# Softmax denominators of an attention kernel: one 1024-wide GpSimd addition per unit in place of two 512-wide ones

## The chip, the core and the metric

The kernel runs on one core of a Trainium2 chip. The metric is the device time of one execution in microseconds (us); lower is better.

## What is computed

The input x is (4, 512, 64, 32). It passes a group norm over 32 groups, and then, per image, a block of attention over the 2048 pixels with 8 heads of 64 channels; both its output and x are added up:

```python
xn = _layernorm(xp, gamma1, beta1)              # xp: (4, 64, 32, 512), group-normed
qkv = xn @ w_qkv + b_qkv
q, k, v = (to_heads(u) for u in jnp.split(qkv, 3, axis=-1))     # (4, 8, 2048, 64)
scores = jnp.einsum('bhqd,bhkd->bhqk', q, k) * scale
attn = jax.nn.softmax(scores, axis=-1)
o = jnp.einsum('bhqk,bhkd->bhqd', attn, v)
o = _layernorm(o, gamma2, beta2) @ w_out + b_out
return x + (o + xn)                             # transposed back to channels first
```

Everything is float32. To keep float32 accuracy on fast matmuls, operands are split into a high half and a remainder ("hi" and "lo").

## The kernel before

The four images are four batches, in a loop with the last one written out apart. In a batch, a prologue normalizes and projects; then the 8 heads run one after another, in pairs (`turn` lists the units of one pass of the loop over pairs, which starts at unit 4 of an even head); then an epilogue normalizes the heads' output and projects it.

A head is 32 **units**. Its 2048 queries are four tiles of W = 512 (q = 0 to 3), and each tile meets its 2048 keys in UPB = 8 units of two key blocks of 128 (j = 0 to 7). For unit u the engines do, each in its own written order and kept apart by semaphores:

- TensorE: the scores of both key blocks, transposed, into PSUM (lines 1046, 1047); then the product of probabilities and v for unit u-2 (lines 1027, 1028); two score products for the row maxima of a later tile (line 994); and in units set by tables, a part of the next head's q/k projection (`QK_PROJ`: three of every four units in units 0 to 14, four matmuls each), of the next pair's v projection (`V_PROJ`, six matmuls each), and v's transposes (`V_TURN`).
- ScalarE: two exponentials PSUM to `probs[:, u % 2]` (line 539), and their copy `ph` in the matmul's format (line 543). Before the exponentials it waits until the addition and the subtraction of unit u-2, which read the same half of `probs`, are done.
- VectorE: two reductions for the maxima (line 687), and `pl = probs - ph` (line 822). In units 3, 7, 11, 15 it first takes the q/k remainders out of PSUM (lines 668, 670).
- GpSimd: adds the unit's two blocks to the tile's denominators (`acc`, one of two accumulators by q % 2), so that `acc[p, query]` sums over key blocks. In the first unit of a tile (j = 0) one instruction adds the two blocks to each other (line 413); in the other seven there are two chained ones (lines 416 and 418), the second behind a wait for the first.

Two units into each tile (`FOLD`, u = 2, 10, 18, 26), ScalarE copies the finished output of the tile before from PSUM to `ot` (line 511), and TensorE's `fold_output` adds its high and low halves and, with `acc` as weights and a column of ones, sums the denominators over the 128 partitions (lines 1010, 1011; each matmul is float32 and shows as two records). VectorE's `take_fold` divides (lines 701, 706). The weights of later heads are split on VectorE at units 21 (line 658) and 23 (line 662).

Of the kernel before, what the change touches and what calls it, by code (L numbers as in the profile page):

```python
# [21 lines left out]
ALU = mybir.AluOpType  # L22
# [3 lines left out]
P = 128  # L26
BATCH, C, T = 4, 512, 2048
HEADS = 8
DH = C // HEADS
# [4 lines left out]
W = 512  # L34
NT = T // W
KB = T // P
UPB = KB // 2
UNITS = NT * UPB
# [7 lines left out]
BANK_MISC = 7  # L46
# [83 lines left out]
def program(nc, x, w_qkv, b_qkv, w_out, b_out, gamma1, beta1, gamma2, beta2, out):  # L130
# [9 lines left out]
    with ctx:  # L140
        def sb(name, shape, dt=F32):
            return ctx.enter_context(nc.sbuf_tensor(name, shape, dt))

        def sem(name):
            return ctx.enter_context(nc.semaphore(name))
# [18 lines left out]
        probs = sb("probs", [P, 2, 2 * W])  # L164
        with ExitStack() as shared:
            sq1 = shared.enter_context(nc.sbuf_tensor("sq1", [P, NK, W], F32))
        ph = sb("ph", [P, 2, 2 * W], F32R)
        pl = sb("pl", [P, 2, 2 * W], F32R)
        acc = sb("acc", [P, 2, W])
        wq_raw = sb("wq_raw", [P, NK, P])  # L170
        w_halves = sb("w_halves", [P, 4, NK, P], F32R)
        wv_raw = sb("wv_raw", [P, NK, P])
# [4 lines left out]
        rs = sb("rs", [P, 2, W])  # L177
# [8 lines left out]
        ones = sb("ones", [P, 1])  # L186
        zero = sb("zero", [P, 1])
# [4 lines left out]
        bn = sb("bn", [P, NK, NT, 6])  # L192
# [2 lines left out]
        gv = sb("gv", [P, NK])  # L195
        gs = sb("gs", [P, NK])
        rstd = sb("rstd", [P, KB])
        bn2 = sb("bn2", [P, KB, 6])
        mv2 = sb("mv2", [P, KB, 2])
        rs2 = sb("rs2", [P, KB])  # L200

        sq = [probs[:, :, :].rearrange("p a (k w) -> p (a k) w", w=W),
              sq1[:, :, :]]
        diag = [acc[:, 0, :], acc[:, 1, :], rs[:, 0, :], rs[:, 1, :]]
        on_st = [rs[:, 0, :], rs[:, 1, :]]
        wo_raw = vt[:, :].rearrange("p (k w) -> p k w", w=W)
        wo_h = v_hl[:, 0, :, :].rearrange("p t c -> p (t c)").rearrange("p (k w) -> p k w", w=W)
# [3 lines left out]
        ps = ctx.enter_context(nc.psum_tensor("ps", [P, 8, W], F32))  # L211
# [22 lines left out]
        row_in = [sem(f"row_in{q}") for q in range(NT)]  # L234

        s_ready, e_ready, ph_ready, pl_ready = sem("s_ready"), sem("e_ready"), sem("ph_ready"), sem("pl_ready")
        acc_step, acc_ready, pv_done = sem("acc_step"), sem("acc_ready"), sem("pv_done")

        fold_full = sem("fold_full")
        ot_ready, rden_ready, o_ready, o_out = sem("ot_ready"), sem("rden_ready"), sem("o_ready"), [sem("o_out0"), sem("o_out1")]  # L240
# [150 lines left out]
        def _(pool):  # L391
# [13 lines left out]
            def unit(slot, u):  # L405

                q, j = divmod(u, UPB)
                pool.wait_ge(e_ready, slot.units * 2 + (2 * u + 2))
                two = [probs[:, u % 2, i * W:(i + 1) * W] for i in range(2)]
                if j == 0:  # L410
                    if q > 1 or not slot.first:
                        pool.wait_ge(fold_full, slot.h * NT + (q - 1))
                    nc.gpsimd.tensor_tensor(acc[:, q % 2, :], two[0], two[1], ALU.add).then_inc(acc_ready, 1)  # L413
                else:
                    pool.wait_ge(acc_ready, slot.units + u)
                    nc.gpsimd.tensor_tensor(acc[:, q % 2, :], acc[:, q % 2, :], two[0], ALU.add).then_inc(acc_step, 1)  # L416
                    pool.wait_ge(acc_step, slot.h * (UNITS - NT) + (u - q))
                    nc.gpsimd.tensor_tensor(acc[:, q % 2, :], acc[:, q % 2, :], two[1], ALU.add).then_inc(acc_ready, 1)  # L418

            def sum_squares(b, ahead, t):  # L420

# [545 lines left out]
        def _(pe):  # L967
# [33 lines left out]
            def fold_output(slot, q):  # L1001

                pe.wait_ge(ot_ready, slot.h * NT + (q + 1))
                pe.wait_ge(acc_ready, slot.units + (q + 1) * UPB)
                for i in range(4):
                    o, w = i * (DH + 1), slice(i * P, (i + 1) * P)
                    nc.tensor.matmul(ps[:, BANK_MISC, o:o + DH], ot[:, w], fold[:, :], start=True, stop=True)  # L1010
                    last = nc.tensor.matmul(ps[:, BANK_MISC, o + DH:o + DH + 1], acc[:, q % 2, w], ones[:, :],  # L1011
                                            start=True, stop=True)
                last.then_inc(fold_full, 1)

            def probs_times_v(slot, u):
# [256 lines left out]
```

## Time and profile before

| | |
|---|---|
| time, median of 3 runs | 4282.28 us (4265.92 to 4284.35) |
| span of the profiled execution, first to last instruction | 4271.9 us |
| TensorE matmuls busy | 3792.6 us (89%) |
| VectorE busy | 3745.2 us (88%) |
| GpSimd busy | 3576.7 us (84%) |
| ScalarE busy | 2729.4 us (64%) |
| mean granted TensorE clock | 0.96 of full |

The profiled execution is known by its span; how far its whole time reaches beyond it is not recorded apart, and the median of the runs is 10.4 us above it. An instruction's duration in the profile includes any time for which it has been issued and is held up by something other than a semaphore. A busy share is thus no proof of work done. Idle time is listed with what ended it.

### The profile page before, as it was taken

To read this page: it belongs to the slowest core of one execution; us is meant where nothing else is said; L and a number is where in the kernel's file an instruction comes from. 1 tells how busy PE (TensorE), PEld (TensorE's weight loads), DVE (VectorE), ACT (ScalarE), POOL (GpSimd) and SP (SyncE) were. 2 spreads that over 40 slices of the span, in tenths; PEclk is the share of its full clock that TensorE was granted. 3 is DMA by queue.
4 is the path that set the end of the run, shared out by engine and by line. 5 is a ranking of instruction groups with operands and counts; after the bars stand their busy time and mean duration, and the time that the engine had idled before them with its cause. 6 is when DMAs were issued, how large, how long until landed. Compare 5 with 4: busy or idle time off the path is not lost.

```text
span 4271.9 us, 64146 instructions
## 1 busy us (share of the span) xinstructions
PE 3792.6 (89%) x16688; PEld 2890.0 (68%) x16688; DVE 3745.2 (88%) x4590; ACT 2729.4 (64%) x4101; POOL 3576.7 (84%) x1996
## 2 busy tenths in 40 slices
PE   5999999987799999998879999999888999999988
PEld 3676767765577777776657777777665777777656
DVE  6989899988798989898879898989878899898985
ACT  2677777765277767776537777767644776767664
POOL 4799999995489999999449999999936999999992
PEclk8999999998899999998989999999988999999998
DMA  2000000011300000001220000000122000000012
GB/s 95 20 18 21 18 20 18 16 49 68 109 20 18 20 18 22 18 16 58 77 89 20 18 21 18 20 18 16 58 91 77 21 15 22 18 21 17 16 57 69
DMA packets 173112, 151.95 MB, mean 36 GB/s; under 512 B 110736, under 2 KB 127632, under 8 KB 170640
## 3 DMA queue, kind: packets, MB, share of 16 engines
q1 hardware_dynamic: 172688, 147.15, 12.2%
q8 instruction: 163, 2.67, 0.3%
q14 instruction: 261, 2.14, 0.2%
HBM read 65.05 MB, written 48.23 MB: 27 GB/s over the span
## 4 chain that ended last, share of the span: by engine, by line
POOL 37%; issue 27%; PE 23%; DVE 8%; ACT 3%; POOLq 1%; DMA 1%; ACTq 0%; DVEq 0%; SPq 0%
POOL acc L416 27%; POOL acc L418 7%; PE ps L974 5%; PE ps L1027 2%; PE ps L994 2%; PE ps L1028 2%; PE ps L1046 2%; ACT probs L539 2%; POOL acc L413 2%; DVE nm L687 2%; PE ps L1047 2%; PE ps L1010 2%; DVE pl L822 1%; PE ps L1011 1%; PE ps L1145 1%
## 5 line engine op out<-in xcount | busy, mean ns | idle before, releaser
L822 DVE TENSOR_TENSOR pl<-probs,ph 128x1024 fp32r<-128x1024 f32 x1024 | 1678.4, 1639 | 147.9 <-ACT ph L543 106.2
L416 POOL TENSOR_TENSOR acc<-acc,probs 128x512 f32<-128x512 f32 x896 | 1621.4, 1810 | 189.7 <-ACT probs L539 118.4
L539 ACT ACTIVATE probs<-ps 128x512 f32<-128x512 f32 x2048 | 1111.4, 595 | 805.2 <-POOL acc L418 495.2
L418 POOL TENSOR_TENSOR acc<-acc,probs 128x512 f32<-128x512 f32 x896 | 1508.5, 1684 | 70.3
L687 DVE TENSOR_REDUCE nm<-ps 128x1 f32<-128x512 f32 x2048 | 1312.3, 680 | 180.2 <-PE ps L994 164.3
L543 ACT ACTIVATE ph<-probs 128x1024 fp32r<-128x1024 f32 x1024 | 1086.6, 1061 | 186.7 <-PE ps L1028 166.1
L1046 PE MATMUL ps<-q_hh,k_hl 128*128 128x512 f32 x2048 | 861.7, 421 | 122.2 <-ACT probs L539 116.2
L1027 PE MATMUL ps<-ph,v_hl 128*128 128x512 f32 x2048 | 831.4, 406 | 153.2 <-ACT ot L511 122.3
L1028 PE MATMUL ps<-pl,v_hl 128*128 128x512 f32 x2048 | 815.1, 398 | 0.0
L1047 PE MATMUL ps<-q_lm,k_h 128*128 128x512 f32 x2048 | 812.5, 397 | 0.0
L994 PE MATMUL ps<-k_hl,q_hh 128*128 128x512 f32 x2048 | 705.9, 416 | 53.6 <-DVE nm L687 39.2
L1027 PEld LDWEIGHTS ps<-ph,v_hl 128*128 128x128 f32 x2048 | 391.7, 191 | 312.2 <-issue 115.0
L1046 PEld LDWEIGHTS ps<-q_hh,k_hl 128*128 128x128 f32 x2048 | 392.6, 192 | 279.3 <-ACT probs L539 184.3
L994 PEld LDWEIGHTS ps<-k_hl,q_hh 128*128 128x128 f32 x2048 | 392.1, 192 | 243.8 <-DVE nm L687 169.5
L974 PE MATMUL ps<-xh,w_halves 128*128 128x512 f32 x1536 | 504.5, 398 | 28.7 <-DVE xl L863 28.7
L1028 PEld LDWEIGHTS ps<-pl,v_hl 128*128 128x128 f32 x2048 | 392.6, 192 | 76.2
L1047 PEld LDWEIGHTS ps<-q_lm,k_h 128*128 128x128 f32 x2048 | 393.3, 192 | 62.5
L974 PEld LDWEIGHTS ps<-xh,w_halves 128*128 128x128 f32 x1536 | 295.0, 193 | 97.3 <-issue 25.8
L413 POOL TENSOR_TENSOR acc<-probs 128x512 f32<-128x512 f32 x128 | 254.3, 1987 | 77.9 <-ACT probs L539 77.9
L974 PE MATMUL ps<-xl,w_halves 128*128 128x512 f32 x768 | 304.4, 396 | 0.0
L1010 PE MATMUL ps<-fold,ot 128*128 128x64 f32 x1024 | 212.0, 291 | 0.0
L424 POOL TENSOR_TENSOR probs<-probs 128x1024 f32<-128x1024 f32 x8 | 18.9, 2363 | 226.6 <-ACT probs L577 226.6
(105 smaller groups left out, 3263.0 us busy)
## 6 DMA issues: line engine op xcount, KB each, us to landing
xb<-in_x_dram SPq DMA_DIRECT2D x16, 1024.0 KB, 8.0
z_scratch<-xb SPq DMA_DIRECT2D x16, 1024.0 KB, 4.6
q_hh<-q_hh SPq DMA_DIRECT2D x128, 128.0 KB, 2.2
k_h<-k_hl SPq DMA_DIRECT2D x128, 128.0 KB, 2.3
vt<-z_scratch SPq DMA_DIRECT2D x64, 256.0 KB, 3.0
out_dram<-vt SPq DMA_DIRECT2D x64, 256.0 KB, 3.1
o_scratch<-o_st SPq DMA_DIRECT2D x112, 128.0 KB, 2.0
ob<-o_scratch SPq DMA_DIRECT2D x16, 896.0 KB, 8.1
```

Source lines behind the costliest of these rows:

```text
L416: nc.gpsimd.tensor_tensor(acc[:, q % 2, :], acc[:, q % 2, :], two[0], ALU.add).then_inc(acc_step, 1)
L418: nc.gpsimd.tensor_tensor(acc[:, q % 2, :], acc[:, q % 2, :], two[1], ALU.add).then_inc(acc_ready, 1)
L539: e = nc.scalar.activation(probs[:, u % 2, i * W:(i + 1) * W], ps[:, BANK_S[(2 * u + i + 64 * s) % 3], :], ACT.Exp, scale=SCALE).then_inc( ...
L543: nc.scalar.activation(ph[:, u % 2, :], probs[:, u % 2, :], ACT.Copy).then_inc(ph_ready, 1)
L687: nc.vector.tensor_reduce(nm4[:, q % 2, i, kc:kc + 1], ps[:, BANK_MX[n % 2], :], op=ALU.max, axis=AX.X, negate=True).then_inc(mx_free[n % ...
L822: nc.vector.tensor_tensor(pl[:, u % 2, :], probs[:, u % 2, :], ph[:, u % 2, :], ALU.subtract).then_inc(pl_ready, 1)
L974: last = nc.tensor.matmul(ps[:, bank, :], a[:, k, :], x[:, k, w], start=(i == 0), stop=(i == len(terms) - 1))
L994: nc.tensor.matmul(ps[:, BANK_MX[n % 2], :], q_hh[s][:, qs:qs + P], k_hl[s][:, kc * W:(kc + 1) * W], start=True, stop=True).then_inc(mx_fu ...
L1027: nc.tensor.matmul(ps[:, BANK_PV, :], v, ph[:, u % 2, i * W:(i + 1) * W], start=(j == 0 and i == 0), stop=False)
L1028: last = nc.tensor.matmul(ps[:, BANK_PV, :], v, pl[:, u % 2, i * W:(i + 1) * W], start=False, stop=(j == UPB - 1 and i == 1))
L1046: nc.tensor.matmul(ps[:, bank, :], k_hl[s][:, k], q_hh[s][:, w], start=True, stop=False)
L1047: nc.tensor.matmul(ps[:, bank, :], k_h1[s][:, k], q_lm[s][:, w], start=False, stop=True).then_inc(s_ready, 1)
```

## The change

The accumulator `acc` becomes 1024 wide for each of its two halves. In each unit with j > 0 one GpSimd addition takes both blocks, `acc += probs` over 1024 columns. With j = 0 one 1024-wide addition of a zero, broadcast along the columns, copies both blocks into it. The semaphore between the two chained additions goes. The fold sums both halves of the accumulator: for each of its four 128-query pieces the matmul with ones is done twice, accumulating in PSUM. To make room, two small tiles of the output's layer norm are placed in memory that is free by then.

```diff
-        acc = sb("acc", [P, 2, W])
+        acc = sb("acc", [P, 2, 2 * W])
...
-        bn2 = sb("bn2", [P, KB, 6])
-        mv2 = sb("mv2", [P, KB, 2])
+        bn2 = bn[:, :, :, :].rearrange("p k t s -> p (k t) s")
+        mv2 = wv_raw[:, 0, 0:2 * KB].rearrange("p (t s) -> p t s", s=2)
...
-        diag = [acc[:, 0, :], acc[:, 1, :], rs[:, 0, :], rs[:, 1, :]]
+        diag = [acc[:, 0, 0:W], acc[:, 1, 0:W], rs[:, 0, :], rs[:, 1, :]]
...
-                two = [probs[:, u % 2, i * W:(i + 1) * W] for i in range(2)]
+                both = probs[:, u % 2, :]
                 if j == 0:
                     if q > 1 or not slot.first:
                         pool.wait_ge(fold_full, slot.h * NT + (q - 1))
-                    nc.gpsimd.tensor_tensor(acc[:, q % 2, :], two[0], two[1], ALU.add).then_inc(acc_ready, 1)
+                    nc.gpsimd.tensor_tensor(acc[:, q % 2, :], both, zero[:, 0:1].to_broadcast([P, 2 * W]), ALU.add).then_inc(acc_ready, 1)
                 else:
                     pool.wait_ge(acc_ready, slot.units + u)
-                    nc.gpsimd.tensor_tensor(acc[:, q % 2, :], acc[:, q % 2, :], two[0], ALU.add).then_inc(acc_step, 1)
-                    pool.wait_ge(acc_step, slot.h * (UNITS - NT) + (u - q))
-                    nc.gpsimd.tensor_tensor(acc[:, q % 2, :], acc[:, q % 2, :], two[1], ALU.add).then_inc(acc_ready, 1)
+                    nc.gpsimd.tensor_tensor(acc[:, q % 2, :], acc[:, q % 2, :], both, ALU.add).then_inc(acc_ready, 1)
...
-                    last = nc.tensor.matmul(ps[:, BANK_MISC, o + DH:o + DH + 1], acc[:, q % 2, w], ones[:, :],
-                                            start=True, stop=True)
+                    for part in range(2):
+                        last = nc.tensor.matmul(ps[:, BANK_MISC, o + DH:o + DH + 1], acc[:, q % 2, part * W + i * P:part * W + (i + 1) * P],
+                                                ones[:, :], start=(part == 0), stop=(part == 1))
```

GpSimd's instructions in the first units of a batch (the REGISTER_ALU and ISA rows are waits and their counting), before:

```order
L413 TENSOR_TENSOR acc<-probs 128x512
L408 REGISTER_ALU
L415 REGISTER_ALU
L416 TENSOR_TENSOR acc<-acc,probs 128x512
L417 ISA
L418 TENSOR_TENSOR acc<-acc,probs 128x512
L408 REGISTER_ALU
```

and in the changed kernel:

```order
L413 TENSOR_TENSOR acc<-probs,zero 128x1024
L408 REGISTER_ALU
L415 REGISTER_ALU
L416 TENSOR_TENSOR acc<-acc,probs 128x1024
L408 REGISTER_ALU
L415 REGISTER_ALU
```

A unit after the first of its tile now holds one addition and no wait between halves. TensorE's part of a fold, in a unit with q/k projection, before:

```order
L974 MATMUL ps<-xl,w_halves 128x512
L1010 MATMUL ps<-fold,ot 128x64
L1011 MATMUL ps<-ones,acc 128x1
L1010 MATMUL ps<-fold,ot 128x64
L1011 MATMUL ps<-ones,acc 128x1
```

and changed (lines have moved up by two, or one):

```order
L972 MATMUL ps<-xl,w_halves 128x512
L1008 MATMUL ps<-fold,ot 128x64
L1010 MATMUL ps<-ones,acc 128x1 x2
L1008 MATMUL ps<-fold,ot 128x64
L1010 MATMUL ps<-ones,acc 128x1 x2
```

Each fold has twelve matmuls where it had eight; nothing is moved past anything else on any engine.

## Rows read from the trace of the kernel before

**Rows 1.** The page: busy time of each engine, and shares of the chain
```profile
PE 3792.6 (89%) x16688; PEld 2890.0 (68%) x16688; DVE 3745.2 (88%) x4590; ACT 2729.4 (64%) x4101; POOL 3576.7 (84%) x1996
...
POOL 37%; issue 27%; PE 23%; DVE 8%; ACT 3%; POOLq 1%; DMA 1%; ACTq 0%; DVEq 0%; SPq 0%
```

**Rows 2.** The page's groups: operation, count | busy us, mean ns | idle before, releaser
```profile
L822 DVE TENSOR_TENSOR pl<-probs,ph 128x1024 fp32r<-128x1024 f32 x1024 | 1678.4, 1639 | 147.9 <-ACT ph L543 106.2
L416 POOL TENSOR_TENSOR acc<-acc,probs 128x512 f32<-128x512 f32 x896 | 1621.4, 1810 | 189.7 <-ACT probs L539 118.4
...
L418 POOL TENSOR_TENSOR acc<-acc,probs 128x512 f32<-128x512 f32 x896 | 1508.5, 1684 | 70.3
...
L543 ACT ACTIVATE ph<-probs 128x1024 fp32r<-128x1024 f32 x1024 | 1086.6, 1061 | 186.7 <-PE ps L1028 166.1
```

**Rows 3.** Who waited for whom: us in total, times, longest
```profile
ACT probs L539 <- POOL acc L418: 495.2, 371, 2.7
ACT probs L539 <- PE ps L1047: 274.8, 249, 4.5
```

**Rows 4.** GpSimd's timeline, third pair of heads: start us, duration us, operation
```profile
689.75 2.28 POOL L413 TENSOR_TENSOR acc<-probs 128x512 f32<-128x512 f32 x1
...
704.37 2.25 POOL L418 TENSOR_TENSOR acc<-acc,probs 128x512 f32<-128x512 f32 x1
706.70 2.25 POOL L416 TENSOR_TENSOR acc<-acc,probs 128x512 f32<-128x512 f32 x1
...
712.63 1.29 POOL L418 TENSOR_TENSOR acc<-acc,probs 128x512 f32<-128x512 f32 x1
713.99 1.29 POOL L416 TENSOR_TENSOR acc<-acc,probs 128x512 f32<-128x512 f32 x1
715.36 2.15 POOL L418 TENSOR_TENSOR acc<-acc,probs 128x512 f32<-128x512 f32 x1
717.47 2.38 POOL L413 TENSOR_TENSOR acc<-probs 128x512 f32<-128x512 f32 x1
```

**Rows 5.** VectorE's timeline over the same stretch
```profile
706.59 1.21 DVE L822 TENSOR_TENSOR pl<-probs,ph 128x1024 fp32r<-128x1024 f32 x1
...
711.32 0.73 DVE L668 SCALAR_TENSOR_TENSOR q_lm<-ps,b_qk,q_hh 64x512 fp32r<-64x512 f32 x1
712.07 0.76 DVE L670 SCALAR_TENSOR_TENSOR k_hl<-ps,b_qk,k_hl 64x512 fp32r<-64x512 f32 x1
712.85 1.29 DVE L687 TENSOR_REDUCE nm<-ps 128x1 f32<-128x512 f32 x2
714.06 2.30 DVE L822 TENSOR_TENSOR pl<-probs,ph 128x1024 fp32r<-128x1024 f32 x1
716.29 1.28 DVE L687 TENSOR_REDUCE nm<-ps 128x1 f32<-128x512 f32 x2
717.49 1.21 DVE L822 TENSOR_TENSOR pl<-probs,ph 128x1024 fp32r<-128x1024 f32 x1
```

**Rows 6.** One line's durations in ns, min/median/max: lines 863 and 431
```profile
L863 DVE SCALAR_TENSOR_TENSOR xl<-gb,par,xh x64: 739/740/5091, 73.2 to 3259.8; 128x512 fp32r<-128x512 f32 x64
...
L431 POOL TENSOR_TENSOR xb<-xb,gb x16: 4514/4960/5003, 59.2 to 3247.7; 128x2048 f32<-128x2048 f32 x16
```

**Rows 7.** The same for GpSimd's lines 424 and 449
```profile
L424 POOL TENSOR_TENSOR probs<-probs x8: 2354/2367/2369, 40.2 to 3219.9; 128x1024 f32<-128x1024 f32 x8
...
L449 POOL TENSOR_TENSOR k_h<-ones,zero x8: 3597/3601/3607, 95.8 to 3267.8; 64x2048 fp32r<-64x2048 f32 x8
```

**Rows 8.** TensorE's timeline, from the first fold matmul to the next scores
```profile
1524.80 0.33 PE L1010 MATMUL ps<-fold,ot 128*128 128x64 f32 x2
...
1526.50 0.48 PE L1046 MATMUL ps<-q_hh,k_hl 128*128 128x512 f32 x1
```

**Rows 9.** ScalarE's timeline: exponentials of unit 8, and a fold's output copy
```profile
714.08 1.09 ACT L539 ACTIVATE probs<-ps 128x512 f32<-128x512 f32 x2 [1.03 <-POOL acc L418]
...
1521.70 0.58 ACT L511 ACTIVATE ot<-ps 128x512 f32<-128x512 f32 x1
...
1527.24 1.09 ACT L539 ACTIVATE probs<-ps 128x512 f32<-128x512 f32 x2 [0.87 <-PE ps L1047]
```

More of the change, by code:

```diff
@@ L236, in program @@
         s_ready, e_ready, ph_ready, pl_ready = sem("s_ready"), sem("e_ready"), sem("ph_ready"), sem("pl_ready")
-        acc_step, acc_ready, pv_done = sem("acc_step"), sem("acc_ready"), sem("pv_done")
+        acc_ready, pv_done = sem("acc_ready"), sem("pv_done")
         fold_full = sem("fold_full")
```

## The prediction

> **Names.** A unit u is one step of two key blocks (32 units to a head, 1024 in all). POOL(u) is GpSimd's addition of a unit's exponentials into the denominators (two 512-wide instructions before, one 1024-wide after), E(u) ScalarE's two exponentials, ph(u) its copy, pl(u) VectorE's subtraction. Every eighth unit, j = 0, opens a new accumulator.
>
> **What bounds the kernel now.** I read the page's busy shares and the chain first [rows 1]. TensorE and VectorE are busy for 88 to 89%, GpSimd 84%, but the chain is 37% GpSimd, nearly all of it lines 416 and 418. Then the groups [rows 2]: the two chained additions average 1810 and 1684 ns. Only 190 and 70 us of idle time stand before them in nearly 1800 instructions, so GpSimd is saturated in the loop. ScalarE's largest wait is for line 418, 495 us; its second is for the score matmuls, 275 us [rows 3]. The exponentials of u+2 overwrite what POOL(u) and pl(u) read, so both must be over.
>
> Next, why an addition that takes 1.29 us in one place takes 2.15 to 2.38 in another [rows 4], beside VectorE in the same microseconds [rows 5]. The subtraction at 714.06 finds the addition of 713.99 running and ends at 716.36, 1.08 us after that one's end at 715.28. The next addition, issued at 715.36, ends at 717.51, 1.15 us after the subtraction. The two never progress together. A subtraction already waiting gets its turn at the addition's end, ahead of the next addition. The additions of 704.37 and 706.70 both took 2.25 us: there the second waited for the subtraction of 706.59. The reductions (line 687) read PSUM and do not take part: 1.29 us for two.
> So what is scarce is the turn shared by additions and subtraction, and it changes hands only between instructions.
>
> The Trainium skill, SBUF — State Buffer, section "Who interferes with whom", states this as an exclusive lock: a VectorE instruction with two SBUF inputs and a GpSimd instruction that reads SBUF block each other for a whole instruction, whichever comes first. The rows agree, and they show it for a longer addition too: a VectorE operation of 0.74 us that waited behind line 431 took 5.09 us, where line 431 itself takes 4.5 to 5.0 [rows 6]. That speaks against this change: it joins two short holds into one long one.
>
> **Part 1, seven of eight units: 512 + 512 becomes 1024.** A 1024-wide addition with nobody in its way takes 2.36 us [rows 7], against 1.29 + 0.08 + 1.29 = 2.66 for the pair [rows 4]. With one subtraction served per unit, the unit before is 1.08 + 1.15 + 0.08 + 1.29 = 3.60 us. After, it is 1.08 + (2.36 - 0.14) = 3.30 us, the 0.14 being the start that an addition hides while it waits (1.29 - 1.15). Saved: 0.30 us.
>
> **Part 2, j = 0 units: one 512-wide becomes one 1024-wide with a zero operand.** Before, 1.29 alone or 1.08 + 1.15 = 2.23 with a subtraction. No row has one real and one broadcast operand. Bounds: 2.36 us, as for two real operands, and 1.9 us, from line 449, where both are broadcast: 3.60 us for 2048 elements, start of about 0.15 off, halved, start added back [rows 7]. I take the middle, 2.1.
> The Trainium skill, GPSIMD Engine Reference, section "3.1 Elementwise — side-by-side cycle accounting", says a two-input operation is held to about 2.6 cycles an element because both inputs share one read port, 4497 ns for 2048. Line 449 at 3.60 us does not follow that, though its 64 partitions may be why. By the page the j = 0 unit would be at 2.36, my upper bound.
>
> **Sum of parts 1 and 2 for the shared turn alone.** Eight units before: 7 x 3.60 + 2.23 = 27.4. After: 7 x 3.30 + 3.30 = 26.4 at the upper bound, 25.9 at the lower. That is 1.0 to 1.5 us a group of eight, times 128 groups, 128 to 190 us. The loop's real pace is 27.7 us a group (the j = 0 additions of 689.75 and 717.47 [rows 4]), so this way of counting fits the kernel before.
>
> **Part 3, the fold.** TensorE's eight fold matmuls ran from 1524.80 to 1526.50, 0.21 us each [rows 8]; four are added, 0.85 us, in 128 folds, 109 us of TensorE. From the end of the output copy (1521.70 + 0.58) to the next exponentials (1527.24) passed 4.96 us [rows 9], and with the fold 5.81. Whether it shows depends on how far E runs ahead of POOL.
>
> **Part 4, what long turns do to VectorE.** Follow one group, u = 2 to 9 of the first half of a head, which holds a fold (u = 2) and q/k remainders on VectorE at u = 3 and 7: 1.54 us each (711.32 to 712.85 [rows 5]), at u = 3 behind 0.66 of take_fold. Rules, all from rows: after a subtraction ends, VectorE can start the next 1.12 us later (two reductions, 1.20, less an overlap of 0.08); E starts 0.16 after what it waits for (712.63 + 1.29 to 714.08 [rows 4, 9]), lasts 1.09, and POOL starts, as an estimate, 0.16 after it; ph lasts 1.06 [rows 2].
> Count from the end of POOL(1), with pl(1) waiting: it ends at 1.08, POOL(2) at 3.30, pl(2) at 4.4. The output copy of unit 2 ended about -2.6, but TensorE needs pl(0) too, over at -2.2, so E(3) starts at -2.2 + 5.81 = 3.6 and ends at 4.7 and POOL(3) 4.8 to 7.16. VectorE is ready for pl(3) at 4.4 + 0.66 + 1.54 + 1.12 = 7.7. POOL(4) took its turn at 7.24. Before, that would have been a hold of 1.29; now pl(3) waits until 9.6 and ends at 10.7. Meanwhile E(5) needs pl(3): it ends at 11.9, and POOL(5) could start at 12.1. pl(4) is ready at 11.8 and goes first, so POOL(5) ends at 15.2, POOL(6) at 18.5, POOL(7) at 21.8. pl(7) is ready at 19.6 + 1.54 + 1.12 = 22.2, 0.35 late for its turn at 21.8; POOL(8) has gone, the same stall follows, and POOL(9) ends at 29.9, or 29.4 with the short j = 0. Middle: 29.6.
> One missed turn costs about 1.46 us: next addition but one at 8.08 after the missed end instead of 6.60. There is no way back either: with one addition per unit there is one turn per unit, whereas the kernel before caught up by serving a subtraction at each half (704.37, 706.70).
> The same walk over the kernel before gives 28.4 for the group (a late pl(3) or pl(7) waits for half a unit), where the rows have 27.7; so it exaggerates a little, and I use the difference, 29.6 - 28.4 = +1.2. There are 56 such groups (28 heads prepare another): **+67 us**. In second halves of heads the subtraction of split weights (units 21 and 23, 23 in every other head) needs a turn of its own and makes pl miss one: an estimate of 1.9 us each, 2.9 a head; and units 24 to 27 (16 to 19 in odd heads) carry six projection matmuls, which puts TensorE some 2.2 us behind over the half. After: 16 x 3.30 + 5.1 - 0.5 for two short j = 0 = 57.4 us. Before: 2 x 27.4 + 5.1 x 1.37 / 2.44 (each stall scaled by the length of the hold, 1.29 + 0.08 to 2.36 + 0.08) = 57.7. I count this as **0**. The last head of a batch, prologue and epilogue: 0 as well, since TensorE, VectorE and transfers set them and the change leaves them alone. Sum: +67 us on a span of 4271.9. The median of the runs lies 10.4 us above that span, and I carry that along: 4282 + 67 = **4349 us**.
>
> **Rivals.**
> (a) Faster: turns are not missed, because subtractions reach their turn in time (I rely on lateness of 0.35 and 0.5 us). Then the saving of 128 to 190 stands, less folds exposed by about 0.4 us in 56 groups, 22: 4282 - 128 + 22 = **4176**, at best 4115. For it: units of 3.60 us are common and need no catch-up. It decides if VectorE's slack, 2.22 + 0.08 - 1.12 = 1.18 us a unit, covers the 1.54.
> (b) No change: the forecast is 4349 = 4282 - 128 + 22 (folds) + 173 of missed turns; if half as many are missed, 86, the time is **4262**. The 109 us of TensorE against the 128, with no turn missed, would give 4263 as well. For it: TensorE is busy 89% and the chain is 23% TensorE.
> (c) Much slower: in a stall POOL, not pl, wins at 11.8 against 12.1, whenever VectorE has more to do. Each then costs another 1.5 us; one in two of some 110 stalls, 80 us: **4429**. For it: the margin is 0.3 us, and take_fold alone is 0.66.
>
> **Chances.** Forecast 0.47, (a) 0.26, (b) 0.15, (c) 0.12. A difference of 0.5%, 21 us, is about what runs of this kernel can tell from none. Faster by more 0.27, within 0.14, slower by more 0.59. The cases have both signs, so the range runs from just under (a) to (c): 4150 to 4445. The forecast's own range is 4305 to 4400.
>
> **What would show it.** Right: the loop's 1024-wide additions are 2.36 alone and 3.2 to 3.3 with a subtraction between; subtractions average well above 1639 ns, with many at 2.5 to 3.5; GpSimd idle time grows from 260 us (lines 416 and 418) to several hundred, released by the exponentials; the chain's GpSimd share turns partly to ScalarE and VectorE. The j = 0 addition reads 1.9 to 2.4 alone. Wrong: GpSimd idle stays near 0.1 us a unit and units last 3.30 (then a); stalls sit only behind folds with VectorE in time (then b); additions alone take something other than 2.36.

## The result, and the profile after

The changed kernel takes 4492.3 us (median of 4 runs, 4464.1 to 4497.1) against 4278.1: 1.049 times the time before, 95% interval 1.046 to 1.053. It is slower, as forecast, but by 214 us where the forecast had 67, and the time lies outside its range (4150 to 4445). The profiled execution spans 4487.6 us.

The page's busy line and chain of the changed kernel (engines in the same order as in [rows 1]):

```profile
PE 4013.7 (89%) x17712; PEld 3050.5 (68%) x17712; DVE 4079.2 (91%) x4590; ACT 2736.2 (61%) x4101; POOL 3099.5 (69%) x1100
...
PE 37%; DVE 35%; issue 20%; POOL 3%; ACT 2%; DVEq 1%; DMA 1%; SPq 0%; ACTq 0%; POOLq 0%
```

GpSimd went from 84% to 69% busy, and its share of the chain from 37% to 3%. It did lose work; it just no longer decides. TensorE and VectorE do. The groups and the waits say in what way (columns as in [rows 2, 3]):

```profile
L416 POOL TENSOR_TENSOR acc<-acc,probs 128x1024 f32<-128x1024 f32 x896 | 2607.5, 2910 | 925.5 <-ACT probs L537 891.3
L820 DVE TENSOR_TENSOR pl<-probs,ph 128x1024 fp32r<-128x1024 f32 x1024 | 2005.0, 1958 | 41.8 <-ACT ph L541 39.0
```

```profile
POOL acc L416 <- ACT probs L537: 891.3, 490, 7.2
ACT probs L537 <- PE ps L1046: 503.6, 392, 7.0
PEld ps L992 <- DVE nm L685: 340.6, 563, 3.6
ACT probs L537 <- DVE pl L820: 305.6, 214, 5.5
```

Against the 190 and 70 us before the additions, and the 495 us for which the exponentials waited for them, in [rows 2, 3], the picture is turned round. Now the additions wait 891 us for the exponentials, and those for the scores (504 us, was 275) and for the subtraction (306 us, was 26). The subtraction itself shows 1958 ns a piece, up from 1639, of work that has not changed.

The places by which the prediction was to be judged are in the second head of the third pair, units 0 to 9. GpSimd's timeline:

```profile
731.22 2.88 POOL L413 TENSOR_TENSOR acc<-probs,zero 128x1024 f32<-128x1024 f32 x1
734.18 6.56 POOL L416 TENSOR_TENSOR acc<-acc,probs 128x1024 f32<-128x1024 f32 x2
742.64 4.87 POOL L416 TENSOR_TENSOR acc<-acc,probs 128x1024 f32<-128x1024 f32 x2 [1.90 <-ACT probs L537]
749.95 6.57 POOL L416 TENSOR_TENSOR acc<-acc,probs 128x1024 f32<-128x1024 f32 x2 [2.44 <-ACT probs L537]
757.12 2.71 POOL L416 TENSOR_TENSOR acc<-acc,probs 128x1024 f32<-128x1024 f32 x1 [0.61 <-ACT probs L537]
759.79 1.89 POOL L413 TENSOR_TENSOR acc<-probs,zero 128x1024 f32<-128x1024 f32 x1
764.12 3.24 POOL L416 TENSOR_TENSOR acc<-acc,probs 128x1024 f32<-128x1024 f32 x1 [2.44 <-ACT probs L537]
```

VectorE's subtractions of units 3 and 4, and all of its work from the subtraction of unit 6 to that of unit 7:

```profile
745.53 3.06 DVE L820 TENSOR_TENSOR pl<-probs,ph 128x1024 fp32r<-128x1024 f32 x1
...
749.71 1.21 DVE L820 TENSOR_TENSOR pl<-probs,ph 128x1024 fp32r<-128x1024 f32 x1
...
755.38 2.21 DVE L820 TENSOR_TENSOR pl<-probs,ph 128x1024 fp32r<-128x1024 f32 x1
757.52 0.73 DVE L666 SCALAR_TENSOR_TENSOR q_lm<-ps,b_qk,q_hh 64x512 fp32r<-64x512 f32 x1
758.27 0.76 DVE L668 SCALAR_TENSOR_TENSOR k_hl<-ps,b_qk,k_hl 64x512 fp32r<-64x512 f32 x1
759.05 1.29 DVE L685 TENSOR_REDUCE nm<-ps 128x1 f32<-128x512 f32 x2
760.26 2.51 DVE L820 TENSOR_TENSOR pl<-probs,ph 128x1024 fp32r<-128x1024 f32 x1
```

And ScalarE's exponentials of unit 9:

```profile
762.88 1.09 ACT L537 ACTIVATE probs<-ps 128x512 f32<-128x512 f32 x2 [2.76 <-DVE pl L820]
```

The two additions of 734.18 took 3.28 us each: the turn-taking pace, forecast at 3.30. Unit 7's addition ended at 759.83. The subtraction, behind 1.5 us of q/k remainders, was ready at 760.26, 0.43 late (forecast 0.35). The next addition had taken its turn, at 759.79, and the subtraction ended at 762.77, 1.09 after that addition. The exponentials started 0.11 later, and GpSimd, with nothing to do, stood for 2.44 us before 764.12. That is the missed turn of part 4, and it stands at unit 3 too (the 2.44 before 749.95). From the end of POOL(1), 737.46, to that of POOL(9), 764.12 + 3.24 = 767.4, the group lasted 29.9 us. The walk had 29.9, or 29.4 with the short j = 0 that this group has.

So the walked group is right to half a microsecond, and the 214 us must lie elsewhere as well. GpSimd's j = 0 additions cut a head into pieces. In the same head they start, before (the first of the head is the 689.75 of [rows 4])

```profile
745.36 2.37 POOL L413 TENSOR_TENSOR acc<-probs 128x512 f32<-128x512 f32 x1
801.55 2.27 POOL L413 TENSOR_TENSOR acc<-probs 128x512 f32<-128x512 f32 x1
```

and in the changed kernel (the first is the 731.22 above)

```profile
788.78 1.88 POOL L413 TENSOR_TENSOR acc<-probs,zero 128x1024 f32<-128x1024 f32 x1
850.33 2.89 POOL L413 TENSOR_TENSOR acc<-probs,zero 128x1024 f32<-128x1024 f32 x1
```

The first 16 units went from 55.6 to 57.6 us, the second 16 from 56.2 to 61.6. The same starts, taken over the whole trace, divide the 216 us by which the profiled span grew:

| where | mean before, us | mean now, us | in all, us |
|---|---|---|---|
| first halves, heads 1 to 6 of each batch (24) | 56.0 | 57.7 | +42 |
| second halves, heads 1 to 6 (24) | 56.5 | 61.9 | +130 |
| first half, seventh head (4) | 56.1 | 58.2 | +8 |
| second half, seventh head (4) | 57.2 | 55.0 | -9 |
| last head, units 0 to 23 (4) | 89.1 | 97.1 | +32 |
| all else (ends of last heads, epilogues, prologues) | | | +12 |

The second halves of heads 1 to 6, which the prediction had at 0, carry most of it. Within them the loss sits in one tile of eight units each: units 24 to 31 of even heads went from 28.0 to 33.2 us, units 16 to 23 of odd heads from 28.6 to 33.1. Those tiles hold the v projections of six matmuls. The seventh head prepares no further pair, so it has neither v projections nor weight splits, and its second half lost nothing.

The two traces also show how far ScalarE runs ahead of GpSimd. Over the first seven heads of each batch, the exponentials of a unit ended a median of 2.06 us (at most 3.6) before its addition started in the kernel before, and 0.16 us (at most 1.3) in the changed one. In 58% of the changed kernel's units the lead is under 0.3 us, in 11% of the units before. GpSimd has lost its backlog, so a late exponential shows at once.

### The profile page after: what moved, and what is told of

Read it like the earlier page. It is cut to its first block, busy times and chain, and to the rows that moved or that the text cites. A ratio compares the mean times of both kernels' runs of the same rounds, so it can differ in the third digit from the quotient of the medians.

```text
span 4487.6 us, 64458 instructions
## 1 busy us (share of the span) xinstructions
PE 4013.7 (89%) x17712; PEld 3050.5 (68%) x17712; DVE 4079.2 (91%) x4590; ACT 2736.2 (61%) x4101; POOL 3099.5 (69%) x1100
## 4 chain that ended last, share of the span: by engine, by line
PE 37%; DVE 35%; issue 20%; POOL 3%; ACT 2%; DVEq 1%; DMA 1%; SPq 0%; ACTq 0%; POOLq 0%
DVE nm L685 15%; DVE pl L820 12%; PE ps L972 6%; PE ps L1026 5%; PE ps L1027 4%; PE ps L992 4%; PE ps L1010 4%; PE ps L1045 4%; PE ps L1046 3%; PE ps L1008 2%; POOL acc L416 1%; DVE q_lm L666 1%; DVE k_hl L668 1%; PE ps L1144 1%; POOL acc L413 1%
## 5 line engine op out<-in xcount | busy, mean ns | idle before, releaser
L416 POOL TENSOR_TENSOR acc<-acc,probs 128x1024 f32<-128x1024 f32 x896 | 2607.5, 2910 | 925.5 <-ACT probs L537 891.3
L820 DVE TENSOR_TENSOR pl<-probs,ph 128x1024 fp32r<-128x1024 f32 x1024 | 2005.0, 1958 | 41.8 <-ACT ph L541 39.0
L1026 PE MATMUL ps<-ph,v_hl 128*128 128x512 f32 x2048 | 867.1, 423 | 137.8 <-DVE pl L820 105.2
L992 PE MATMUL ps<-k_hl,q_hh 128*128 128x512 f32 x2048 | 739.9, 428 | 170.2 <-DVE nm L685 154.5
L1027 PE MATMUL ps<-pl,v_hl 128*128 128x512 f32 x2048 | 834.0, 407 | 0.0
L1046 PE MATMUL ps<-q_lm,k_h 128*128 128x512 f32 x2048 | 830.7, 406 | 0.0
L1027 PEld LDWEIGHTS ps<-pl,v_hl 128*128 128x128 f32 x2048 | 405.1, 198 | 77.8
L413 POOL TENSOR_TENSOR acc<-probs,zero 128x1024 f32<-128x1024 f32 x128 | 298.9, 2335 | 97.7 <-ACT probs L537 97.7
L1010 PE MATMUL ps<-ones,acc 128*128 128x1 f32 x2048 | 296.5, 249 | 0.0
L1010 PEld LDWEIGHTS ps<-ones,acc 128*128 128x128 f32 x2048 | 282.1, 200 | 0.0
```

Source lines behind the costliest of these rows:

```text
L820: nc.vector.tensor_tensor(pl[:, u % 2, :], probs[:, u % 2, :], ph[:, u % 2, :], ALU.subtract).then_inc(pl_ready, 1)
L992: nc.tensor.matmul(ps[:, BANK_MX[n % 2], :], q_hh[s][:, qs:qs + P], k_hl[s][:, kc * W:(kc + 1) * W], start=True, stop=True).then_inc(mx_fu ...
L1026: nc.tensor.matmul(ps[:, BANK_PV, :], v, ph[:, u % 2, i * W:(i + 1) * W], start=(j == 0 and i == 0), stop=False)
L1027: last = nc.tensor.matmul(ps[:, BANK_PV, :], v, pl[:, u % 2, i * W:(i + 1) * W], start=False, stop=(j == UPB - 1 and i == 1))
L1046: nc.tensor.matmul(ps[:, bank, :], k_h1[s][:, k], q_lm[s][:, w], start=False, stop=True).then_inc(s_ready, 1)
```

## The experiments

Each kernel was timed beside the kernel before on the same chip; ratios are to that, with 95% intervals. The expectations weigh two theories. The long-turn theory says that a 1024-wide addition holds the turn so long that VectorE's subtraction misses it. The fold theory says that the four more matmuls of each fold on TensorE are the slowdown.

**1. Wide accumulator, short additions.** Two 512-wide additions per unit again, and one for j = 0. The second half of the accumulator is opened at j = 1 with the zero operand. The additions are not chained as they were before:

```diff
...
-                    nc.gpsimd.tensor_tensor(acc[:, q % 2, :], acc[:, q % 2, :], both, ALU.add).then_inc(acc_ready, 1)
+                    nc.gpsimd.tensor_tensor(half[0], half[0], two[0], ALU.add)
+                    other = zero[:, 0:1].to_broadcast([P, W]) if j == 1 else half[1]
+                    nc.gpsimd.tensor_tensor(half[1], other, two[1], ALU.add).then_inc(acc_ready, 1)
```

> The wide accumulator and the doubled fold of the changed kernel, but two 512-wide additions per unit again (unchained; one 512-wide for j = 0, and the second half of the accumulator is opened at j = 1 with a zero operand). Nothing but the length of a GpSimd instruction and the j = 0 form is undone. Long-turn theory (a 1024-wide addition holds the turn it shares with VectorE's subtraction, and the subtraction misses it): the slowdown goes but for what the fold costs, 4280 to 4310 us, and units of 3.60 us come back. Fold theory (the four more matmuls per fold on TensorE are the slowdown): it stays, 4380 us or more.

Measured: 4368.2 us, 1.021 (1.018 to 1.024). Between the two: more than half of the slowdown goes with the long instructions, but 84 us stay, where the fold was to cost 30 at most. The chain's wait, 70 us of idle time in [rows 2], is gone here too, so 84 is likely too low for the fold alone.

**2. The fold alone, on the kernel before.**

```diff
-                    last = nc.tensor.matmul(ps[:, BANK_MISC, o + DH:o + DH + 1], acc[:, q % 2, w], ones[:, :],
-                                            start=True, stop=True)
+                    for part in range(2):
+                        last = nc.tensor.matmul(ps[:, BANK_MISC, o + DH:o + DH + 1], acc[:, q % 2, w], ones[:, :],
+                                                start=True, stop=True)
```

> The kernel before, whose fold does each matmul with ones twice (the second repeats the first): the added TensorE work alone. Long-turn theory: mostly hidden, since the exponentials run up to 2.3 us ahead of GpSimd there, 4280 to 4310 us. Fold theory: all 128 x 0.85 us = 109 us or more show, 4387 us and over.

Measured: 4422.6 us, 1.033 (1.030 to 1.036), +138 us. The long-turn theory alone fell here: the four matmuls cost more than TensorE's whole 0.85 x 128 = 109 us, not 0 to 30. Most of it again lies in second halves: those of heads 1 to 6 went from 56.5 to 60.8 us, the first halves from 56.0 to 56.6.

**3. The long additions alone.** The changed kernel with `for part in range(1)` in the fold, so that the denominators lack half of the keys.

> The changed kernel without the second matmul of each pair in the fold, so that denominators lack the second half of the accumulator: the long additions alone. Long-turn theory: GpSimd has no backlog left, so each fold's 0.85 us is now on the path in 112 to 128 folds: about -95 to -110 us, 4380 to 4400 us, and still over 2% slower than before. Fold theory: back to before less the 128 us of shorter additions, 4150 to 4280 us.

Measured: 4438.3 us, 1.037 (1.034 to 1.039). So a single fold returns 54 us of the 214, and the fold theory falls as well: the long additions alone cost 154 us. Each part alone costs 138 and 154; together they cost 214 and not 292. Both show mostly in the same place: second halves of heads 1 to 6 take 60.8 us with the fold alone, 60.2 with the long additions alone and 61.9 with both.

**4. Less work on VectorE in four units.** The reductions of units 3, 7, 11 and 15 read 128 of 512 columns, so the maxima are of fewer keys:

```diff
...
-                nc.vector.tensor_reduce(nm4[:, q % 2, i, kc:kc + 1], ps[:, BANK_MX[n % 2], :], op=ALU.max, axis=AX.X,
+                nc.vector.tensor_reduce(nm4[:, q % 2, i, kc:kc + 1], ps[:, BANK_MX[n % 2], 0:cols], op=ALU.max, axis=AX.X,
...
-                    reduce_max(slot.h + ahead, q, step, slot.mx, slot.mx_half, 2 * u + i)
+                    reduce_max(slot.h + ahead, q, step, slot.mx, slot.mx_half, 2 * u + i, cols=P if u in (3, 7, 11, 15) else W)
```

> The changed kernel, where in units 3, 7, 11 and 15 of a head (those with q/k remainders on VectorE) the two reductions for the row maxima read 128 of their 512 columns (the maxima are then of fewer keys). It takes some 0.8 us from VectorE in those four units, so that the subtraction is ready 0.4 us before its turn and not 0.35 after. Long-turn theory: GpSimd's idle time of 2.1 to 2.4 us at units 9 and 17 goes, and part of that at 5 and 13: -80 to -150 us, 4340 to 4410 us. If VectorE's lateness there does not matter: within 15 us of the changed kernel.

Measured: 4376.3 us, 1.022 (1.020 to 1.025), 116 us less than the changed kernel, as the long-turn theory had it. Eight reductions shortened by 0.39 us (679 to 286 ns) in each of 32 heads are 101 us of VectorE, and the kernel gained a little more. Whether any relief of VectorE would do this to the kernel before is left to experiment 8.

**What the fold does to TensorE.** TensorE's timeline of fold_twice_before, around one fold:

```profile
220.69 0.33 PE L1010 MATMUL ps<-fold,ot 128*128 128x64 f32 x2
220.85 0.56 PE L1012 MATMUL ps<-ones,acc 128*128 128x1 f32 x4
...
222.86 0.56 PE L1012 MATMUL ps<-ones,acc 128*128 128x1 f32 x4
223.28 0.48 PE L1047 MATMUL ps<-q_hh,k_hl 128*128 128x512 f32 x1
...
224.32 0.63 PE L1028 MATMUL ps<-ph,v_hl 128*128 128x512 f32 x1
224.74 0.63 PE L1029 MATMUL ps<-pl,v_hl 128*128 128x512 f32 x1
...
229.54 0.39 PE L1028 MATMUL ps<-ph,v_hl 128*128 128x512 f32 x1
229.77 0.39 PE L1029 MATMUL ps<-pl,v_hl 128*128 128x512 f32 x1
```

and the table by stretch of the same run (busy us of each engine; PEclk is the granted clock):

```profile
200.00:224.30 24.30, 22.69 (x110) 18.14 (x109) 21.80 (x26) 15.40 (x25) 22.28 (x12) 1.00 0.00 1
224.30:227.70 3.40, 3.40 (x9) 2.67 (x8) 1.01 (x2) 1.91 (x3) 2.31 (x2) 0.51 0.18 39
227.70:240.00 12.30, 12.30 (x55) 9.40 (x54) 10.80 (x14) 9.04 (x14) 9.27 (x6) 1.00 0.01 1
```

Twelve matmuls with 1 or 64 columns run from 220.69 to 223.28. A microsecond later the clock is at half speed, 1.2 GHz, for 3.4 us, and the same 512-wide matmuls come 0.43 us apart in place of 0.23. The records of the clock in the traces allow a count. Of the 108 folds in the first seven heads of the batches, 46 were followed by half speed within 5 us in this run, and 37 in the changed kernel. In the kernel before, with eight matmuls to a fold, it was 3. The mean granted clock gives the half-speed time as 2 x (1 - clock) x span: 0.962 in the kernel before, some 330 us, of which 46 lie in the first seven heads of the batches, 75 in units 0 to 23 of the last ones, and 207 in what is left, prologues and epilogues above all; 0.945 in the changed one, 494; 0.940 in fold_twice_before, 530. The next two runs test whether that has a price.

**5. The same fold with wide moving operands.** The column of ones becomes 64 columns of 1/512, the fold's matrix for the output is scaled alike, and the results get more PSUM columns:

```diff
...
-                                                ones[:, :], start=(part == 0), stop=(part == 1))
+                                                avg_c[:, 0:DH], start=(part == 0), stop=(part == 1))
```

> The changed kernel, whose denominator matmuls in the fold have 64 moving columns (all of 1/512, with the output's fold matrix scaled alike) in place of one; same count of matmuls, same weights. Four runs so far show the granted clock at half speed for 331 us in the kernel before, 497 us in the changed one and 534 us where the fold alone was doubled. Clock theory (the longer row of one-column matmuls is followed by a stretch at the lower clock, and that is half of the fold's price): the half-speed time falls to about 380 us as in fold_once_after, and the time by 30 to 60 us, 4430 to 4460 us. If only the time of the instructions counts: 4485 to 4500 us, since 64 columns take as long as one or longer.

Measured: 4450.4 us, 1.042 (1.040 to 1.044), mean clock 0.959: half-speed time 367 us. The same number of instructions with the same weights takes 42 us less by the times and some 31 by the ratios, which take out the difference between chips. None of the 108 folds was followed by half speed. The lower clock is part of the fold's price.

**6. The same time in dense work.** Two more copies of each of the two maxima matmuls in fold units (`for _ in range(2)` around the matmul of line 994, ahead of the real one).

> The kernel before with four more 512-wide matmuls in each fold unit (the two maxima products of that unit are computed three times over), 0.9 us of dense TensorE work in place of the doubled fold's 0.85 us of one-column matmuls. Clock theory: half-speed time stays near 331 us and the cost is clearly below fold_twice_before's +138 us: +30 to +80 us, 4315 to 4365 us. If the price is TensorE's time alone: the same, 4400 to 4430 us.

Measured: 4351.1 us, 1.018 (1.016 to 1.020), clock 0.959. 0.9 us of 512-wide matmuls cost 78 us where 0.85 us of one-column ones cost 138. Only 2 of the 108 folds were followed by half speed. So of those 138 some 60 would go with the clock, if the two kinds of matmul differ in nothing else that matters here, and the rest is TensorE's time: more than half of its 109 us shows, at a place where I had it hidden.

**7 and 8. Short reductions in every unit, changed kernel and control.** `cols=P` in the edit of experiment 4, in the changed kernel and in the one before.

> The changed kernel with all reductions of the unit loop reading 128 of 512 columns: VectorE is relieved by 0.8 us in every unit, so that no subtraction misses its turn for VectorE's sake. Long-turn theory: what is left is the fold and the clock; GpSimd's waits of 2.2 to 2.7 us after units 7, 15, 21 and 23 are gone: 4290 to 4350 us. If missed turns are not the cause, the time stays within 30 us of short_reductions_after, 4376 us.

> The control: the kernel before with the same short reductions. It is bound by the 3.60 us of additions and subtraction per unit and catches up by itself, so VectorE's relief brings little: 4230 to 4285 us by the long-turn theory. If VectorE were the general bound of both kernels, it would gain as much as the changed one, 100 us and more.

Measured: 4314.6 us, 1.009 (1.007 to 1.011), and 4250.3 us, 0.995 (0.994 to 0.997). The same relief of VectorE is worth 178 us to the changed kernel and 22 to the one before. So VectorE's load is not a bound that both kernels share. This is the clearest sight of what a long turn does: it makes VectorE's punctuality matter.

**9. Weight splits.** Only one column in 128 is split at units 21 and 23 (`wq_l[:, :, 0:1]` and so on); later heads use stale low halves.

> The changed kernel where the weight splits on VectorE in the loop (units 21 and 23) do one column in 128, so later heads use weights whose low halves are stale: the second halves of heads, which the prediction had at 0. If a split takes a turn of its own and makes the subtraction miss one (the idle 2.7 us at units 23 and 55 of a pair): 24 q/k and 12 v splits, 1.5 to 2.5 us each, -50 to -90 us, 4400 to 4440 us. If those units are limited by TensorE anyway: -20 us or less, 4470 to 4490 us.

Measured: 4457.3 us, 1.042 (1.040 to 1.045): 35 us less than the changed kernel, between the two expectations. That is 1 us for each of 36 places. Second halves of heads 1 to 6 came from 61.9 to 60.3 us, so the splits account for 1.6 of the 5.4 us that these lost. The rest stands in the tiles with the v projections.

What TensorE does there is seen in unit 27 of the first head of the third pair of the changed kernel, which has six v-projection matmuls and follows a fold. ScalarE and GpSimd:

```profile
712.20 1.13 ACT L537 ACTIVATE probs<-ps 128x512 f32<-128x512 f32 x2 [3.83 <-PE ps L1046]
...
713.49 2.38 POOL L416 TENSOR_TENSOR acc<-acc,probs 128x1024 f32<-128x1024 f32 x1 [3.85 <-ACT probs L537]
```

TensorE, the last scores and what follows them:

```profile
712.00 0.39 PE L1045 MATMUL ps<-q_hh,k_hl 128*128 128x512 f32 x1
712.24 0.47 PE L1046 MATMUL ps<-q_lm,k_h 128*128 128x512 f32 x1
712.50 0.63 PE L1026 MATMUL ps<-ph,v_hl 128*128 128x512 f32 x1
```

and the stretches around it (columns as in the table above):

```profile
705.00:711.00 6.00, 6.00 (x38) 5.33 (x37) 5.19 (x5) 2.95 (x5) 3.24 (x2) 1.00 0.00 0
711.00:716.00 5.00, 5.00 (x19) 4.05 (x19) 1.74 (x4) 2.19 (x3) 2.38 (x1) 0.66 0.14 30
```

TensorE is busy throughout; the exponentials wait 3.83 us for its scores, and GpSimd 3.85 for them. That wait is TensorE's work at full clock. The half speed comes only behind it, at 712.5, where the time of one matmul in the timeline goes from 0.39 to 0.63 us, and delays the units after.

**10. A smaller lump for VectorE.** The k remainder, which stood with the q remainder ahead of the subtraction, goes behind it:

```diff
...
                 nc.vector.tensor_tensor(pl[:, u % 2, :], probs[:, u % 2, :], ph[:, u % 2, :],
                                         ALU.subtract).then_inc(pl_ready, 1)
+                if t is not None and slot.has_next:
+                    qk_remainders(slot.h + 1, 1 - s, t, half=1)
```

> The changed kernel with the k remainder of units 3, 7, 11 and 15 moved behind that unit's subtraction: no work is left out, 0.76 us is only moved past the subtraction. Long-turn theory: at units 7 and 15 the subtraction is then ready 0.4 us before its turn, 56 stalls of 1.5 to 2.4 us go, and TensorE, which waits for the k remainder before the next projection, gives some back: -30 to -100 us, 4390 to 4460 us. If only the sum of VectorE's work counts: no change, 4480 to 4500 us.

Measured: 4647.6 us, 1.086 (1.084 to 1.088), the worst of all. Its waits, in us, show why:

```profile
PEld ps L977 <- DVE k_hl L671: 214.3, 96, 4.5
PE ps L977 <- DVE k_hl L671: 178.1, 96, 4.2
```

TensorE may not start the next projection before the remainder has left the PSUM bank. Behind the subtraction, the remainder also waits for the subtraction's turn, and TensorE stands 178 us for it. The 214 us of its weight loads are the same stretches, counted on the other queue. I had named that wait in the expectation and mis-sized it. As a test of the missed turns it decides nothing, and its mean clock is 0.929.

**11. Both costs taken away.** Experiment 7 with the single fold, so that the denominators lack half of the keys.

> The changed kernel with the fold's second matmuls left out (denominators lack half the keys' blocks) and all loop reductions over 128 of 512 columns: the shorter GpSimd work is kept, and both costs are taken away, TensorE's and VectorE's lateness. If these two are all that stands against the change, the saving of 128 us comes out against all_short_reductions_before (4250 us): 4120 to 4180 us. If a third cost hides in a 1024-wide addition (GpSimd has less backlog, so any late exponential shows), 4200 to 4260 us.

Measured: 4223.4 us, 0.987 (0.985 to 0.989): faster than the kernel before, but ahead of its control (0.995) by 27 us only, where the additions save 128. Something else stood against them.

**12 and 13. The rest: lighter TensorE units.** `terms` over `range(NK // 2)` in the unit loop's projections, in experiment 11 and in its control; q, k and v then lack half of their channels.

> long_additions_only (single fold, short reductions, 1024-wide additions), where the projections inside the unit loop sum only half of their channels: two or three matmuls in a unit in place of four or six, so TensorE has no heavy units left apart from the folds. long_additions_only came out 27 us ahead of its control and not 70 to 130. Theory: what is missing is that the exponentials cannot run ahead of a 1024-wide addition by more than about 1 us, so every TensorE-heavy unit shows; then it comes here within reach of the pure turn-taking pace, 3.25 us a unit, and 90 to 130 us ahead of its own control. Rival: the missing part lies in the additions and subtractions themselves, and the lead stays near 27 us.

> The control: all_short_reductions_before with the same half projections. Theory: bound by 3.60 us a unit and 2.23 at j = 0 whatever TensorE does, so a small gain over 4250 us: 4180 to 4240 us.

Measured on one chip: 4145.4 us, 0.972 (0.969 to 0.974), against 4261.5, 0.998 (0.997 to 0.999). The lead grew from 27 to 116 us, nearly the 128 that was worked out. The control missed its expectation (4180 to 4240) and did not gain: its clock is 0.945 and 468 us are at half speed, against 287 in experiment 12, so that some of the lead may be the clock. A cleaner measure is a tile at full speed throughout. In odd heads, units 8 to 15 take 26.9 us here and 27.4 in the control. Units 24 to 31 take 26.2, near the 25.9 to 26.4 that parts 1 and 2 worked out for eight units. So the change's saving is real and is there once little on TensorE or VectorE is late; what the long addition takes away is the reserve against lateness. GpSimd's waits for the exponentials tell the same, 617.6 us in experiment 11, and in experiment 12:

```profile
POOL acc L416 <- ACT probs L537: 458.0, 353, 5.7
```

**14. A version that beats both.** Experiment 1 with the single fold and fifteen additions to a tile, as before. The first addition of each accumulator (j = 0 and j = 1) takes both blocks, and one more joins the two at the end:

```diff
...
+                if j < 2:
+                    nc.gpsimd.tensor_tensor(half[j], two[0], two[1], ALU.add).then_inc(acc_ready, 1)
+                else:
+                    nc.gpsimd.tensor_tensor(half[0], half[0], two[0], ALU.add)
+                    nc.gpsimd.tensor_tensor(half[1], half[1], two[1], ALU.add).then_inc(acc_ready, 1)
+                if j == UPB - 1:
+                    pool.wait_ge(acc_ready, slot.units + u + 1)
+                    nc.gpsimd.tensor_tensor(half[0], half[0], half[1], ALU.add).then_inc(acc_done, 1)
```

> A version meant to beat both: the wide accumulator as two separate 512-wide ones, so that no addition waits for the one before it, but as many and as short additions as before (j = 0 opens the first with both blocks, j = 1 the second, j = 2 to 7 add one block to each, and one more 512-wide addition a tile joins them) and the single fold. halves_wide was 54 us faster than fold_twice_before with the same fold, short additions and no chain. Long-turn plus fold theory: none of the changed kernel's costs, and up to 54 us off before: 4220 to 4270 us. If wide accumulators or lost order were a cost by themselves: 4280 us or more.

Measured: 4242.1 us, 0.991 (0.989 to 0.993), 37 us faster than the kernel before. The group of the second additions in its profile:

```profile
L419 POOL TENSOR_TENSOR acc<-acc,probs 128x512 f32<-128x512 f32 x768 | 1294.1, 1685 | 0.0
```

Before, 70.3 us stood before the chained ones [rows 2]; now none, since nothing waits for the first half. The additions stay short. That this wait is what the 37 us come from was not tested apart.

## Why the prediction was wrong, point by point

- **What bounds the kernel before: right.** The pace is the turns of additions and one subtraction. In all_short_reductions_before and before_half_projection, relief of VectorE and then of TensorE too left 22 and 9 us of gain, the second at a lower clock.
- **Part 1: right.** 3.28 us a unit was measured where 3.30 was worked out, and 2.34 alone (the shortest of line 416) for 2.36. The 128 us of saving exist; experiment 12 shows 116, some of which may be the clock.
- **Part 2: at the lower bound.** The j = 0 addition took 1.89 us where nothing held it; I took 2.1, from between 1.9 and 2.36. That is 0.2 x 128 = 27 us to the good at most. The estimate that the prediction draws from the Trainium skill, GPSIMD Engine Reference, section "3.1 Elementwise — side-by-side cycle accounting", was 2.36. The measurement decides: the addition with a broadcast zero took 1.89 us, one with two real operands 2.34.
- **Part 3 and the sum: the first step that failed.** I left open whether the fold's 0.85 us shows, charged it in the walked group and nowhere else, and did not ask what the longer row of small matmuls does to TensorE's clock. Alone, on the kernel before, it costs 138 us, some 60 of them with the clock; in the changed kernel 54, of which 31 to 42 go with the clock. And it shows in second halves, where the sum had nothing for it.
- **Part 4, the walked group: right in mechanism and place.** Turns are missed at units 3 and 7, at unit 7 by 0.43 us where I had 0.35. 29.4 us were worked out for the group with a short j = 0, and 29.9 measured in the group shown. Over first halves the difference is 1.7 us in 16 units against 2.4 forecast: the term of +67 came to +50.
- **Part 4, second halves of heads at 0: the step that failed most.** The working had 57.7 us before and 57.4 after. Measured are 56.5 and 61.9, so it was 1.2 us too high for the kernel before and 4.5 too low for the changed one: +5.4 in each of 24 heads, 130 us. I scaled a few stalls by the length of the hold instead of walking these units as I had the first ones. They have TensorE's heaviest units, two folds and the weight splits. The kernel before carried them because the exponentials ran a median of 2.06 us ahead of the additions. A 1024-wide addition leaves 0.16. I had used that same reserve for the fold of the walked group.
- **The last head of a batch at 0: failed too, for a reason not foreseen.** I had it set by engines that the change leaves alone. Its units 0 to 23 took 8.0 us longer in each batch, 32 us in all. The loss is in units 8 to 15 (29.3 to 37.6 us). There VectorE also splits the output weights and takes the statistics of the output. The same missed turns stand there, with 2.44 us of GpSimd idle each, beside a longer wait behind the fold (6.67 us in the second batch, was 1.44). With the single fold (experiment 3) these units stay at 37.0 us, and with short reductions (experiment 7) they take 34.4. So VectorE's lateness has a part in it and the longer fold hardly any; the rest is open. GpSimd there in the changed kernel:

```profile
2115.18 2.40 POOL L416 TENSOR_TENSOR acc<-acc,probs 128x1024 f32<-128x1024 f32 x1 [6.67 <-ACT probs L537]
...
2126.34 2.38 POOL L416 TENSOR_TENSOR acc<-acc,probs 128x1024 f32<-128x1024 f32 x1 [2.44 <-ACT probs L537]
2131.16 2.34 POOL L416 TENSOR_TENSOR acc<-acc,probs 128x1024 f32<-128x1024 f32 x1 [2.44 <-ACT probs L537]
```

- **Rivals.** (a) is out: turns are missed, and its 4176 is what a kernel with neither late VectorE nor heavy TensorE would near (experiment 12: 4145). (b) is out. (c), that GpSimd and not the subtraction wins in a stall, was not needed: after the stall of unit 3 the subtraction started at 749.71 and the addition at 749.95, 0.24 us apart where I had 0.3. TensorE's 109 us were offered as a rival for no change only. As an addition to the missed turns, at the 54 us that experiment 3 shows, the fold would have brought the forecast to 4349 + 54 = 4403, still 89 us short.
- **The signs.** Additions alone and in turn, the longer subtractions and GpSimd's growing idle time came as listed. The chain's GpSimd share was to go to ScalarE and VectorE: VectorE's went from 8% to 35% and TensorE's, which I had not named, from 23% to 37%, while ScalarE's stayed at 2 to 3%.
- **The range** was made of whole cases, each with a single cause. The two causes occurred together, and no case had both.

## What to carry to other kernels

Where two engines take turns at something that changes hands only between instructions, the length of an instruction is also the price of being late: joining two cheap ones saves their start (0.3 us in 3.6 here) and nearly doubles the hold that the other engine waits out when it misses its turn (1.37 to 2.44 us). Before merging, count for every unit of the period, the heaviest above all, whether each partner is ready in time, and walk those units, not the average ones. If what is wanted is to drop a chained wait, separate accumulators do it without longer instructions (experiment 14, 0.9% faster).

## What the runs showed of the hardware that was not expected

- A row of twelve float32 matmuls with 1 or 64 moving columns, 2.6 us in an otherwise dense stream, was followed by half speed, 1.2 GHz, after 46 of 108 folds where a row of eight was after 3; the half-speed time rose from some 330 to 530 us a run. In the changed kernel, the same twelve with 64 columns throughout took it to none of 108 (mean clock 0.945 to 0.959), and the time fell by 31 to 42 us.
- What was read from the kernel before holds for the long additions too: a subtraction that waits for its turn is served before the GpSimd instruction that is next in line, even though that follows within 0.08 us. The subtraction of 760.26 is the other case: it came 0.43 us late, and waited for the whole of the next addition.
- A 1024-wide GpSimd addition with a broadcast zero takes 1.88 to 1.89 us, one with two real operands 2.34.
- Less work can mean no less time: with half of the projections gone, the control stayed within 9 us of the kernel before, at a mean clock of 0.945 in place of 0.962.
